# First attention of a transformer block: exponentials kept in PSUM, scores of head pairs as 32-row products

**Profiler page.** One profiled execution on the slowest core, in us unless ns is written; L12 is line 12 of the kernel. 1 busy time (PEld: TensorE's weight loads), 2 busy tenths in 40 slices (PEclk: granted clock), 3 DMA queues, 4 the chain that ended last, 5 costly groups with the idle time before them and its releaser, 6 DMA issues. The chain is left out here.

```text
span 401.5 us, 6170 instructions; the slowest of 8 cores (397.2 to 401.5 us)
## 1 busy us (share of the span) xinstructions
PE 354.7 (88%) x2095; PEld 273.5 (68%) x2095; DVE 271.5 (68%) x634; ACT 201.5 (50%) x695; POOL 121.0 (30%) x149
## 2 busy tenths in 40 slices
PE   6798989859969998989999999998888686899996
PEld 6334544534538766778788878886776586899974
DVE  1577969799756876857775887567445179698610
ACT  1025635943846767658475865565341171386400
POOL 1035295296005462314132322312021076100000
PEclk9699999988999999999999999999998999699999
DMA  5982992000000006500810030103099071000001
GB/s 159 313 180 63 219 273 67 1 2 0 1 2 2 2 0 153 162 2 12 252 52 2 1 106 3 51 0 105 20 259 331 8 234 48 0 2 2 1 8 39
DMA packets 17171, 31.48 MB, mean 78 GB/s; under 512 B 4722, under 2 KB 5234, under 8 KB 17140
## 3 DMA queue, kind: packets, MB, share of 16 engines
q1 hardware_dynamic: 16372, 30.13, 26.5%
q10 hardware_dynamic: 768, 0.95, 1.0%
HBM read 30.56 MB, written 0.46 MB: 77 GB/s over the span
## 5 line engine op out<-in xcount | busy, mean ns | idle before, releaser
L932 POOL TENSOR_TENSOR a_msq<-a_msq,a_eps 125x4 f32<-125x4 f32 (+1 forms) x32 | 12.7, 398 | 96.8 <-ACT a_squares L959 96.8
L959 ACT ACTIVATE a_squares<-a_proj 125x128 bf16<-125x128 f32 (+1 forms) x112 | 29.6, 290 | 10.6 <-PE a_proj L1294 10.5
L934 POOL TENSOR_TENSOR a_root<-a_msq,neg_half 125x4 f32<-125x4 f32 (+1 forms) x32 | 32.6, 1018 | 2.5
L1135 DVE TENSOR_TENSOR a_probsT_lo<-a_pt,a_probsT_hi 125x336 fp32r<-125x336 f32 x31 | 15.5, 500 | 23.0 <-ACT a_probsT_hi L990 23.0
L652 PEld LDWEIGHTS a_pt<-ident,a_probs 112*125 112x125 f32 x96 | 14.0, 191 | 24.6 <-DVE a_probs L563 21.6
L990 ACT ACTIVATE a_probsT_hi<-a_pt 125x336 fp32r<-125x336 f32 x31 | 14.5, 468 | 28.9 <-PE a_m L1294 23.5
L652 PE MATMUL a_pt<-ident,a_probs 112*125 112x112 f32 x96 | 17.5, 292 | 9.7 <-DVE a_probs L563 6.8
L1104 DVE TENSOR_TENSOR a_kn<-a_proj,a_root 125x512 f32<-125x512 f32 (+1 forms) x28 | 19.3, 688 | 8.2 <-POOL a_root L934 8.1
L959 ACT ACTIVATION_READ_ACCUMULATOR a_squares<-a_proj 125x1 f32 (+1 forms) x112 | 24.5, 221 | 0.0
L562 DVE TENSOR_SCALAR a_probs<-a_probs,a_rsum 112x359 f32<-112x359 f32 x32 | 21.7, 678 | 1.1
L981 ACT ACTIVATE a_probs<-a_s,a_nmax 112x375 f32<-112x375 f32 x32 | 19.0, 593 | 4.1 <-DVE a_nmax L1123 4.1
(11 more groups left out here) (398 smaller groups left out, 1167.9 us busy)
## 6 DMA issues: line engine op xcount, KB each, us to landing
pre_wq_loaded<-in_L_xattn_Wq SPq DMA_DIRECT2D x4, 1024.0 KB, 10.3
a_wo_loaded<-in_L_xattn_Wo SPq DMA_DIRECT2D x4, 1024.0 KB, 9.5
pre_late_w_gate_loaded<-in_L_ffn_W_gate SPq DMA_DIRECT2D x1, 2752.0 KB, 16.1
pre_late_w_up_loaded<-in_L_ffn_W_up SPq DMA_DIRECT2D x1, 2752.0 KB, 21.1
f_w_down_loaded<-in_L_ffn_W_down SPq DMA_DIRECT2D x1, 2560.0 KB, 11.4
pre_wk_loaded<-in_L_xattn_Wk SPq DMA_DIRECT2D x4, 512.0 KB, 7.3
a_wv<-in_L_xattn_Wv SPq DMA_DIRECT2D x4, 512.0 KB, 5.4
a_wq<-in_L_xattn_Wq SPq DMA_DIRECT2D x1, 1024.0 KB, 14.0
```

Source lines behind the costliest of these rows:

```text
L934: pool.tensor_tensor(root[0:rows, m % 4, :], msq[0:rows, m % 4, :], neg_half[0:rows, :].broadcast_to([rows, G]), ALU.pow).then_inc(roots, 1)
L959: ins = act.activation(squares[0:rows, m % 4, cols], unit_bank(m)[0:rows, cols], ACT.Square, scale=SCALE, accum_out=msq[0:rows, m % 4, j:j ...
L1135: dve.tensor_tensor(probsT[1][:, :, n % G, :].bitcast(FP32R), pt_bank(n)[0:KR, 0:KT * S].rearrange("p (t s) -> p t s", t=KT), probsT[0][:, ...
```

**Old kernel.**

| what | value |
|---|---|
| profiled execution, its own time | 403.32 us |
| its span on the slowest core (core 5) | 401.5 us (cores: 397.2 to 401.5) |
| mean granted TensorE clock, die 0 and die 1 | 0.978, 0.972 |
| busy over the span | PE 354.7, DVE 271.5, ACT 201.5, POOL 121.0 us |
| 72 to 84 us: busy of 12 us, clock | PE 9.92, DVE 9.66, ACT 10.43, POOL 6.06; 1.00 |
| 84 to 96 us: busy of 12 us, clock | PE 8.78, DVE 11.89, ACT 2.59, POOL 11.78; 0.72 |
| 96 to 108 us: busy of 12 us, clock | PE 11.27, DVE 9.94, ACT 9.20, POOL 0.46; 1.00 |

**Computes.**

```python
x = x + _L0_xattn_ref(_layernorm(x, axis=-1), ctx_1024, ...)

def _L0_xattn_ref(x, y, Wq, bq, ...):      # H = 16 heads of HD = 32, DCA = 16
    y_dca, y_main = y[:, -DCA:, :], y[:, :-DCA, :]          # 16 and 359 context rows
    k_dca = _ln(kv_dca[:, :, 0], kn_dca_w, kn_dca_b)
    q = _ln((x @ Wq + bq).reshape(b, s1, H, HD), qn_w, qn_b)
    k = _ln(kv[..., :HD], kn_w, kn_b)
    ctx = _attn(qT, k.transpose(0, 2, 1, 3), v.transpose(0, 2, 1, 3))
    ctx_dca = _attn(qT, k_dca.transpose(0, 2, 1, 3), v_dca.transpose(0, 2, 1, 3))
    return (ctx + ctx_dca) @ Wo + bo
```

**Change tried.** The exponentials are written over the scores in their PSUM bank instead of into `probs`; the multiply by the reciprocal reads that bank and writes `probs`. A bank is therefore free once the multiply is done, not once the exponential is. The zeroed copy of the queries and its GpSimd work are dropped: `qT` holds a chunk once, and a head's product uses its own 32 rows of `qT` and `keysT`. The products of two neighbouring heads are issued together on every second head, on different rows of the array, and wait for the multiply of head n - 1 (`pnorms`) instead of the exponential of n - 2.

```diff
@@ -172,7 +170,7 @@
         nmean, msq, rstd = sb("nmean", [P, KT + 2, H]), sb("msq", [P, KT + 2, H]), sb("rstd", [P, KT + 2, H])
         kn, qn = sb("kn", [KR, KT, D]), sb("qn", [S, D])
         raw_d, sq_d, kn_d = raw[0:DR, :], sq[0:DR, 0, :], raw[0:DR, :]
-        keysT, qT = sb("keysT", [P, NG, KV]), sb("qT", [P, H, S])
+        keysT, qT = sb("keysT", [P, NG, KV]), sb("qT", [P, NG, S])
         vals = sb("vals", [KR, B, KT, D])
         probs, probsT = sb("probs", [S, 4, KV]), sb("probsT", [KR, 2, KT, G, S])
         nmax, sums, rsum = sb("nmax", [S, 4, 2]), sb("sums", [S, 4, 2]), sb("rsum", [S, 4, 2])
@@ -280,17 +272,9 @@
                 pool.tensor_tensor(by_head(outs[k]), by_head(centred_rows(k)), rstd[0:rows, k, :].unsqueeze(2).broadcast_to([rows, H, HD0]),
                                    ALU.mult).then_inc(normed, 1)
 
-            def queries(c, b):
-
-                pool.wait_ge(q_affine, b * NG + c + 1)
-                pool.tensor_tensor(qT[:, G * c:G * c + G, :], q_all[:, c % 2, :].unsqueeze(1).broadcast_to([P, G, S]),
-                                   head_rows[:, :].unsqueeze(2).broadcast_to([P, G, S]), ALU.mult).then_inc(q_ready, 1)
-
             tnorm.root_of(pool, 0)
             for k in range(LAST_ROWS + 1):
                 normalise(k, 0)
-            for c in range(NG):
-                queries(c, 0)
             pool.wait_ge(w_o, 32)
 
             for b in range(B):
@@ -302,9 +286,6 @@
                         normalise((3, 5, 6, 7).index(h), b + 1)
                     if h == 8:
                         pool.tensor_tensor(x_all[:, b, :], x_all[:, b, :], bo[0:S, :], ALU.add).then_inc(x_biased, 1)
-                    if ahead and h >= 12:
-                        queries(h - 12, b + 1)
-
 
             for n, ((rows, hi, lo), arrived, g) in enumerate(((pre.wk, pre.wk_in, 0), (pre.wq, pre.wq_in, 0), (pre.wk, pre.wk_in, 1))):
                 pool.wait_ge(arrived[g], 16)
@@ -342,17 +323,14 @@
                     ins.then_inc(keys_ready, 1)
                     return
                 act.activation(keysT[:, c, NM:KV], kdT[:, c, b * ND:(b + 1) * ND], ACT.Copy).then_inc(keys_ready, 1)
-                act.wait_ge(q_ready, b * NG + c - 1)
-                act.activation(q_all[:, c % 2, :], chunk_bank(c, b)[:, KV:KV + S], ACT.Identity, bias=qb, scale=qw).then_inc(q_affine, 1)
+                act.activation(qT[:, c, :], chunk_bank(c, b)[:, KV:KV + S], ACT.Identity, bias=qb, scale=qw).then_inc(q_ready, 1)
 
             def exp(h, n):
 
                 act.wait_ge(maxes, n + 1)
-                if n >= 4:
-                    act.wait_ge(pts, n - 3)
-                act.activation(probs[:, h % 4, 0:NM], scores_bank(n)[0:S, 0:NM], ACT.Exp, bias=nmax[:, h % 4, 0:1],
+                act.activation(scores_bank(n)[0:S, 0:NM], scores_bank(n)[0:S, 0:NM], ACT.Exp, bias=nmax[:, h % 4, 0:1],
                                accum_out=sums[:, h % 4, 0:1])
-                act.activation(probs[:, h % 4, NM:KV], scores_bank(n)[0:S, NM:KV], ACT.Exp, bias=nmax[:, h % 4, 1:2],
+                act.activation(scores_bank(n)[0:S, NM:KV], scores_bank(n)[0:S, NM:KV], ACT.Exp, bias=nmax[:, h % 4, 1:2],
                                accum_out=sums[:, h % 4, 1:2]).then_inc(exps, 1)
 
             def pt_out(h, n):
@@ -559,8 +535,10 @@
                     dve.wait_ge(exps, n + 1)
                     dve.reciprocal(rsum[:, h % 4, :], sums[:, h % 4, :]).then_inc(rsums, 1)
                     dve.wait_ge(rsums, n + 1)
-                    dve.tensor_scalar(probs[:, h % 4, 0:NM], probs[:, h % 4, 0:NM], rsum[:, h % 4, 0:1], None, ALU.mult)
-                    dve.tensor_scalar(probs[:, h % 4, NM:KV], probs[:, h % 4, NM:KV], rsum[:, h % 4, 1:2], None, ALU.mult).then_inc(pnorms, 1)
+                    if n >= 4:
+                        dve.wait_ge(pts, n - 3)
+                    dve.tensor_scalar(probs[:, h % 4, 0:NM], scores_bank(n)[0:S, 0:NM], rsum[:, h % 4, 0:1], None, ALU.mult)
+                    dve.tensor_scalar(probs[:, h % 4, NM:KV], scores_bank(n)[0:S, NM:KV], rsum[:, h % 4, 1:2], None, ALU.mult).then_inc(pnorms, 1)
                     if b:
                         if h == 0:
                             pt_out(H - 1, n - 1)
@@ -624,24 +602,25 @@
                 if c == 0:
                     pe.wait_ge(normed, nth(KT, b))
                 if b or c >= 2:
-                    pe.wait_ge(q_affine, b * NG + c - (0 if b else 1))
+                    pe.wait_ge(q_ready, b * NG + c - (0 if b else 1))
                 bank_ = chunk_bank(c, b)
                 for t in range(KT):
                     pe.transpose(bank_[:, t * KR:(t + 1) * KR], kn[:, t, c * P:(c + 1) * P], ident[0:KR, 0:KR])
                 pe.transpose(bank_[:, KV:KV + S], qn[:, c * P:(c + 1) * P], ident[0:S, 0:S]).then_inc(trs, 1)
 
-            def score(h, n, b):
+            def score_pair(h, n, b):
                 if n == 2:
-                    pe.wait_ge(q_affine, NG)
-                    pe.wait_ge(d_kdt, 1)
+                    pe.wait_ge(q_ready, NG)
                 if n == TO_PROJ:
                     pe.wait_ge(unit_v, EB * B)
                 if n >= 4:
-                    pe.wait_ge(exps, n - 3)
+                    pe.wait_ge(pnorms, n - 2)
                 if h % G == 0:
                     pe.wait_ge(keys_ready, NG + 1 + (b - 1) * NG + h // G + 1 if b else NG + 1)
                     pe.wait_ge(q_ready, b * NG + h // G + 1)
-                pe.matmul(scores_bank(n)[0:S, 0:KV], qT[:, h, :], keysT[:, h // G, :], start=True, stop=True).then_inc(scores, 1)
+                for j in range(2):
+                    its = slice(HD0 * ((h + j) % G), HD0 * ((h + j) % G) + HD0)
+                    pe.matmul(scores_bank(n + j)[0:S, 0:KV], qT[its, h // G, :], keysT[its, h // G, :], start=True, stop=True).then_inc(scores, 1)
 
             def pt(h, n, b):
@@ -704,19 +683,18 @@
             values(1, 0)
 
             pe.wait_ge(normed, LAST_ROWS + 1)
-            pe.wait_ge(q_affine, NG - 1)
+            pe.wait_ge(q_ready, NG - 1)
             for g in range(NG):
                 ins = pe.transpose(tbank[:, g * DR:(g + 1) * DR], kn_d[:, g * P:(g + 1) * P], ident[0:DR, 0:DR])
             ins.then_inc(d_knt, 1)
             pe.wait_ge(d_raw, 2)
-            for n in range(2):
-                score(n, n, 0)
+            score_pair(0, 0, 0)
 
             for b in range(B):
                 for h in range(H):
                     n = b * H + h
-                    if n + 2 < B * H:
-                        score((h + 2) % H, n + 2, (n + 2) // H)
+                    if h % 2 == 0 and n + 2 < B * H:
+                        score_pair((h + 2) % H, n + 2, (n + 2) // H)
                     if n >= 1:
                         pt((h - 1) % H, n - 1, b if h else b - 1)
                     if b:
```

More of the change, by code:

```diff
@@ L165, in phase_attention0 @@
         qw, qb, kw, kb, dw, db = (columns[:, i:i + 1] for i in range(6))
-        head_rows = sb("head_rows", [P, G])
-        q_all = sb("q_all", [P, 2, S])
         dcaT = sb("dcaT", [P, CT, DR])
@@ L188, in phase_attention0 @@
             "first_in", "w_k", "w_q", "w_d", "w_v", "w_o"))
-        vd_patch, set_up, params_late = sem("vd_patch"), sem("set_up"), sem("params_late")
+        vd_patch, params_late = sem("vd_patch"), sem("params_late")
         wk_centred, inverted, kq_hi, kq_split = sem("wk_centred"), sem("inverted"), sem("kq_hi"), sem("kq_split")
@@ L193, in phase_attention0 @@
         centred, squared, msqs, rooted, normed = (sem(n) for n in ("centred", "squared", "msqs", "rooted", "normed"))
-        keys_ready, q_affine, q_ready = sem("keys_ready"), sem("q_affine"), sem("q_ready")
+        keys_ready, q_ready = sem("keys_ready"), sem("q_ready")
         maxes, exps, rsums, pnorms = sem("maxes"), sem("exps"), sem("rsums"), sem("pnorms")
@@ L263, in _ @@
         def _(pool):
[L264 to L269, removed]
             outs = [kn[:, 0, :], kn[:, 1, :], kn[:, 2, :], qn[:, :], kn_d[:, :]]
@@ L467, in first_queries @@
                 dve.wait_ge(keys_ready, c + 1)
-                if c >= 2:
-                    dve.wait_ge(q_ready, c - 1)
-                dve.tensor_scalar(q_all[:, c % 2, :], chunk_bank(c, 0)[:, KV:KV + S], qw, qb, ALU.mult, ALU.add).then_inc(q_affine, 1)
+                dve.tensor_scalar(qT[:, c, :], chunk_bank(c, 0)[:, KV:KV + S], qw, qb, ALU.mult, ALU.add).then_inc(q_ready, 1)
             def last_keys():
```

**Effect.** Slower: a run takes 4.6% more time than it did.

The changed kernel takes 422.24 us (median of 4 runs, 421.12 to 423.29) against 403.56 us (4 runs, 403.41 to 404.89): a ratio of 1.0455, with a 95% interval of 1.042 to 1.049. It is 18.7 us slower. Of the experiments further down, one had two of its four runs and three had one on a die at a disturbed clock; the ratios leave these out, and single times are given there in place of a median.

The account below looks back on a forecast made before the run. VectorE was taken to set the pace where the change acts, its multiplies stretched by waiting beside GpSimd. The terms, -12.4 + 4 + 2.5 + 2 - 1.5 = -5.4 us, gave 398.0 us, range 392.5 to 402.8.

Parts of the forecast that it names:

- the account of what 32 rows change: In the first attention's score products, two on different rows may overlap and return 0.3 us a head of TensorE's time.
- 1.5 us off: Term of -1.5 us in the sum, after naming overlapping products and the dropped GpSimd queries, which free little at the start.
- Pairs ahead of the transposes: Two products issued just ahead of waiting transposes delay one on every second head; 2 to 3 us, in the second batch.
- The strongest way that the prediction named against itself: Each of 16 pairs pays 0.8 us for products and 0.38 for slower multiplies: 18.9 against 12.4 us, 410 us; slower overall 0.11.
- The waits of the multiplies: VectorE's normalising multiplies wait beside GpSimd's subtract, 12.4 us over 32 heads; reading PSUM makes this vanish.
- about 6 us of slower multiplies: A normalising multiply from PSUM costs about 0.6 us, 0.19 more on 32 heads; perhaps 4 us of it on the path.
- output products that had run hidden in the wait: Four output products, hidden in the multiplies' wait before, come back with about 2 us.

**Why the prediction was wrong.**

Forecast was 398.0 us with a range of 392.5 to 402.8; measured 422.24 us.

**The main cause of the measured outcome is what the 32-row products do to TensorE's clock.** With nothing changed but the rows of the score products, 128 to 32, the kernel before went from 403.7 to 423.4 us (the zeroed copy of the queries on GpSimd goes with it); with exponentials in PSUM already, from 397.0 to about 415 us. Of the whole loss they carry 12.7 us if the pairs are put in first and 18 if they are put in last; the pairs carry the rest, 12.5 or 7. In the changed kernel the granted clock from 38 to 112 us is 0.74 to 0.82 on the eight cores, where it was 0.95 to 0.98, and transposes that the change doesn't touch went from a mean of 292 to 401 ns. More idle time is not the reason: with the pairs kept but on 128 rows TensorE was busy for 59.4 of 74 us at a clock of 0.98, and in the changed kernel for 61.2 at 0.74. In the kernel with single 32-row products (0.75 to 0.82), a product of the identity added before every score raised the clock to 0.93 to 0.95 when it took 128 rows (413 us), and left it at 0.70 to 0.79 when it took 32 (432 us); nothing but the rows of the added product differs between the two. The Trainium skill, page "TensorE: Matmul & The Clock Gate", section "What's actually happening", says that a monitor of how busy TensorE has been sets its clock, between 1.2 and 2.4 GHz. By that rule the two levels agree with the traces; the busy share of the profile's rows does not predict which one is granted, since nearly equal shares came with 0.98 and 0.74, and the measurement decides.

**The step that failed** is the account of what 32 rows change. The prediction said that two products on different rows may overlap and return 0.3 us a head of TensorE's time, and had no term for the clock: it put what 32 rows do to it at nothing, without a reason. The overlap is real: at the full clock four instructions of a pair took 0.89 us where the same four on 128 rows took 1.51 us (0.31 us a head), so the 0.3 us was well sized; the sum took only 1.5 us off for it and for the dropped GpSimd queries, without a working. The Trainium skill, page "TensorE: Matmul & The Clock Gate", section "The mechanism", describes products in different row groups of the array as running concurrently. By that rule the trace agrees. But everything else on TensorE then ran at a lower clock: 32 rows in place of 128 under the pairs cost about 12.7 us with the overlap counted, and about 18 us without pairs, where nothing overlaps.

**Pairs ahead of the transposes: right in mechanism, mis-sized.** The prediction put 2 to 3 us on the transposes that stand behind a pair in the second batch item. With pairs on 128 rows, at a clock near 1, the kernel took 409.0 and 410.1 us against 397.0 with single products: 12.5 us. Two things were off. The 494 ns in the groups by line are of one instruction, and a float32 product is two, so a pair is 1.51 us and not 0.8 to 1.0. And the delay closes a loop: pair, transposes, copy-out on ScalarE, next exponential, reciprocal, multiply, next pair; a turn took 4.13 us for two heads, 2.07 a head, where the kernel before had 1.53. That loop is half of it, 6.3 us in the second item. The other 6.4 us were lost in the first item, where the prediction had put nothing, and their cause stays open. On 32 rows, where a pair is shorter, pairs cost some 7 us (about 415 to 422.2). The strongest way that the prediction named against itself had each of the 16 pairs pay for two products and two slower multiplies, 6.5 us more in all, 410 us. That is the time of the kernel with pairs on 128 rows (5.9 us more than before), but partly by luck: it priced a pair at 0.8 us and not 1.51, and had nothing of the clock, so it doesn't explain the 422.24 us either.

**The waits of the multiplies: gone, as forecast.** 12.4 us of standing beside GpSimd were to vanish, and about 6 us of slower multiplies to come in. Measured: the large multiply takes 592 ns from PSUM beside a GpSimd subtract of 4.52 us or without one (0.41 us alone and 3.95 us beside one before; the estimate was 0.6), and the two multiplies of 32 heads are 26.1 us (32 x (0.592 + 0.225)) instead of 32.9. With the exponentials in PSUM as the only part, the kernel is 6.7 us faster, 397.04 us. The prediction's terms for this part come to 6.4 us: 12.4 off, 4 back for the part of the slower multiplies that it put on the path, and 2 back for output products that had run hidden in the wait. That the sum is so close is partly luck, as the terms were not told apart and one effect was in none of them: from 84 to 96 us TensorE had stood idle behind the multiplies, once for 3.16 us, at a clock of 0.72, and with the exponentials in PSUM that slice is full and at 1.00. The Trainium skill, page "SBUF — State Buffer", section "Who interferes with whom", says that VectorE's two-port modes and GpSimd exclude each other for a whole instruction, and that a VectorE instruction with at most one SBUF input outside those modes does not contend. By that rule the traces agree: the same multiply stood for 3.95 us with input and output in SBUF and never over 0.6 us from PSUM. Which mode it ran in, they do not show.

Put in one after the other, the parts are -6.7 (PSUM), +12.5 (pairs) and +12.7 us (32 rows under pairs). Their sum, 18.5 us, is bound to meet the measured difference and proves nothing by itself. Taken in the other order, 32 rows cost 18 us and the pairs then 7: the two are not independent. One reason is that two products on 32 rows overlap in a pair, and two on 128 rows do not.

**What to carry to other kernels.**

Before cutting the rows of a frequent TensorE product, look at what else TensorE does in that stretch: the clock is common to all of it, and a product that uses a quarter of the rows can take speed from its neighbours even where TensorE's busy share stays the same. Put the parts of a change in one at a time where they touch different engines: one part here was worth 6.7 us, and the other two buried it. In a software pipeline, price a reordering by the period of the loop it closes, not by the delay of one instruction, and count how many instructions one product is.

**What the runs showed that was not expected.**

- The granted clock of TensorE fell with the rows its products used, at an equal busy share: 0.98 with score pairs on 128 rows, 0.74 on 32. In the 128-row scores of before, 96 of the 128 query rows are zeros, and the clock stood at 1.00 all the same. How the rows of the different products weigh against each other was not measured.
- Work added to TensorE can pay for itself: 32 filler products on 128 rows, 10.6 us of its time, left the kernel at about 413 us where it had about 415 without them (ratios to before 1.022 and 1.028, with intervals that just touch), so no slower; on 32 rows the same filler cost 17 us.
- A 32-row product by itself is no shorter than a 128-row one at the same clock: its two instructions took 0.88 us at the full clock with the full-row filler, those of the kernel before 0.79 to 0.88.
